# Wq, Wk and Wv read as rows in memory order, 256 KB a transfer, with the normalised x in the same order of channels

## The diff under test

Wq, Wk and Wv are read in chunks of 128 consecutive rows of memory, 256 KB each, one row of 2 KB to a partition, so partition j of chunk c now holds input channel 128(j mod 4) + 32c + j div 4. To match, the normalisation writes its row with the channels in that order (it reads x with a stride), so that a transposed chunk has the same channels on its partitions. ln1's gain and bias are read into a tile of their own, in the same order, by eight transfers of 32 x 4 single elements on ScalarE's queue, ahead of the transfer of all columns. Wo is read as before. Wq has a semaphore for each chunk, and the lists of ScalarE, VectorE and GpSimd are reordered in some places.

```diff
--- before.py
+++ after.py
@@ -116,7 +116,9 @@
         minus_half = sb("minus_half", [P, TILES])
         spare = sb("spare", [P, 1])
         cols = sb("cols", [P, 6 * KC + FC])
-        ln1_g, ln1_b, bq, bk, ln2_g, ln2_b = (cols[:, i * KC:(i + 1) * KC] for i in range(6))
+        ln1_cols = sb("ln1_cols", [P, 2 * KC])
+        ln1_g, ln1_b = ln1_cols[:, 0:KC], ln1_cols[:, KC:2 * KC]
+        bq, bk, ln2_g, ln2_b = (cols[:, i * KC:(i + 1) * KC] for i in range(2, 6))
         b1_cols = cols[:, 6 * KC:]
         stats, moments = sb("stats", [P, 2, NT, 6]), sb("moments", [P, 2, NT, 2])
         var_eps, rstd = sb("var_eps", [P, 2, NT]), sb("rstd", [P, 2, NT])
@@ -227,7 +229,7 @@
 
         x_loaded = [sem(f"x{t}_loaded") for t in range(NT)]
         wq_split = [sem(f"wq{c}_split") for c in range(KC)]
-        wq_loaded, w_loaded = [sem(f"wq{c}_loaded") for c in range(2)], [None] + [sem(f"w{c}_loaded") for c in "kvo"]
+        wq_loaded, ln1_cols_loaded, w_loaded = [sem(f"wq{c}_loaded") for c in range(KC)], sem("ln1_cols_loaded"), [None] + [sem(f"w{c}_loaded") for c in "kvo"]
         w_hi_done = [sem(f"w{c}_hi_done") for c in "qkvo"]
         w_split = [None] + [sem(f"w{c}_split") for c in "kvo"]
         mask_loaded, cols_loaded, bv_loaded, bo_loaded, b2_loaded = (
@@ -272,6 +274,12 @@
 
         @block.sync
         def _(sp):
+
+
+            def load_rows(i, c, loaded):
+                rows = wqkvo[i].rearrange("p c h -> (p c) h")
+                sp.dma_start(w_raw[i][:, c], rows[c * P:(c + 1) * P]).then_inc(loaded, 16)
+
             def load_w1(n):
 
                 if n == 1:
@@ -290,15 +298,20 @@
                     sp.wait_ge(tile_done[NT - 1], n - 1)
                 sp.dma_start(w2_raw[n % 2][:, :, :], w2[n]).then_inc(w2_loaded[n % 2], 16)
 
-            for half in range(2):
-                for t in range(2 * half, 2 * half + 2):
-                    sp.dma_start(x[:, t, :], x_tiles[t]).then_inc(x_loaded[t], 16)
-                chunks = slice(2 * half, 2 * half + 2)
-                sp.dma_start(w_raw[0][:, chunks], wqkvo[0][:, chunks]).then_inc(wq_loaded[half], 16)
-            sp.dma_start(w_raw[1][:, :, :], wqkvo[1]).then_inc(w_loaded[1], 16)
+            sp.dma_start(x[:, 0, :], x_tiles[0]).then_inc(x_loaded[0], 16)
+            sp.dma_start(x[:, 1, :], x_tiles[1]).then_inc(x_loaded[1], 16)
+            load_rows(0, 0, wq_loaded[0])
+            load_rows(0, 1, wq_loaded[1])
+            sp.dma_start(x[:, 2, :], x_tiles[2]).then_inc(x_loaded[2], 16)
+            sp.dma_start(x[:, 3, :], x_tiles[3]).then_inc(x_loaded[3], 16)
+            load_rows(0, 2, wq_loaded[2])
+            load_rows(0, 3, wq_loaded[3])
+            for c in range(KC):
+                load_rows(1, c, w_loaded[1])
             for t in range(TILES, NT):
                 sp.dma_start(x[:, t, :], x_tiles[t]).then_inc(x_loaded[t], 16)
-            sp.dma_start(w_raw[2][:, :, :], wqkvo[2]).then_inc(w_loaded[2], 16)
+            for c in range(KC):
+                load_rows(2, c, w_loaded[2])
             sp.dma_start(bv_all[:, :], rows_dram[0].partition_broadcast(P)).then_inc(bv_loaded, 16)
             sp.dma_start(bo_all[:, :], rows_dram[1].partition_broadcast(P)).then_inc(bo_loaded, 16)
             sp.dma_start(mask[:, :, :], adj).then_inc(mask_loaded, 16)
...
@@ -479,19 +492,25 @@
 
         @block.scalar
         def _(act):
+            for g in range(2):
+                for c in range(KC):
+                    act.dma_start(ln1_cols[c:P:KC, g * KC:(g + 1) * KC],
+                                  cols_dram[:, g * KC + c].rearrange("(j p) -> p j", j=KC),
+                                  allow_slow_non_contiguous=True).then_inc(ln1_cols_loaded, 16)
             act.dma_start(cols[:, :], cols_dram).then_inc(cols_loaded, 16)
 
             def wq_hi_of(c):
-                act.wait_ge(wq_loaded[c // 2], 16)
+                act.wait_ge(wq_loaded[c], 16)
                 act.activation(w_hi[0][:, c, :], w_raw[0][:, c], ACT.Copy).then_inc(w_hi_done[0], 1)
 
             def weight_hi(i):
-                act.wait_ge(w_loaded[i], 16)
+                act.wait_ge(w_loaded[i], 16 * (KC if i < 3 else 1))
                 act.activation(w_hi[i][:, :, :], w_raw[i][:, :, :], ACT.Copy).then_inc(w_hi_done[i], 1)
 
             def first_hi(half, k):
                 tokens = slice(half * HALF, (half + 1) * HALF)
                 if half == 0 and k == 0:
+                    act.wait_ge(ln1_cols_loaded, 32 * KC)
                     act.wait_ge(cols_loaded, 16)
                 act.wait_ge(t_done, KC * half + k + 1)
                 act.activation(nxT_hi[0][:, k, tokens], first_t[k][:, tokens], ACT.Identity, scale=ln1_g[:, k:k + 1],
@@ -607,8 +626,8 @@
 
             act.wait_ge(filled, 2)
             act.activation(spare[:, :], minus_half[:, 0:1], ACT.Copy)
+            wq_hi_of(0)
             first_hi(0, 0)
-            wq_hi_of(0)
             first_hi(0, 1)
             wq_hi_of(1)
             first_hi(0, 2)
@@ -619,18 +638,18 @@
             wq_hi_of(3)
             first_hi(1, 0)
             first_hi(1, 1)
+            first_hi(1, 2)
             first_raw(1, 2)
-            first_hi(1, 2)
             first_hi(1, 3)
             first_raw(1, 3)
             weight_hi(1)
             take_q(0, 0)
-            weight_hi(2)
             take_q(0, 1)
             take_q(0, 2)
+            weight_hi(2)
+            take_q(0, 3)
+            weight_hi(3)
             affine(0, nxT_hi, nx_hi_done)
-            weight_hi(3)
-            take_q(0, 3)
             affine(0, nxT_raw, nx_done)
             take_k(0, 0)
             take_k(0, 1)
...
@@ -745,13 +764,15 @@
 
             def ln_norm(t):
                 dve.wait_ge(rstd_done[0], 1 + min(t, 2) + (t >= TILES))
-                dve.tensor_scalar(z1[t // TILES][:, t % TILES, :], x[:, t, :], moments[:, 0, t, 0:1], rstd[:, 0, t:t + 1],
+                by_rows = z1[t // TILES][:, t % TILES, :].rearrange("n (p c) -> n p c", c=KC)
+                dve.tensor_scalar(by_rows, x[:, t, :].rearrange("n (c p) -> n p c", c=KC), moments[:, 0, t, 0:1], rstd[:, 0, t:t + 1],
                                   ALU.subtract, ALU.mult).then_inc(zn_done[0], 1)
 
             def nx_raw(half, k):
 
                 tokens = slice(half * HALF, (half + 1) * HALF)
                 if half == 0 and k == 0:
+                    dve.wait_ge(ln1_cols_loaded, 32 * KC)
                     dve.wait_ge(cols_loaded, 16)
                 dve.wait_ge(nx_hi_done, KC * half + k + 1)
                 dve.tensor_scalar(nxT_raw[0][:, k, tokens], first_t[k][:, tokens], ln1_g[:, k:k + 1], ln1_b[:, k:k + 1],
@@ -910,14 +931,14 @@
             ln_eps(1, 2)
             ln_norm(0)
             ln_norm(1)
+            wq_lo_of(0)
             nx_raw(0, 0)
-            wq_lo_of(0)
             first_lo(0, 0)
             ln_stats(2)
             ln_stats(3)
             ln_aggr(2)
+            nx_raw(0, 1)
             ln_aggr(3)
-            nx_raw(0, 1)
             ln_eps(2, 4)
             first_lo(0, 1)
             first_lo(0, 2)
@@ -934,8 +955,8 @@
             first_lo(1, 3)
             ln_stats(4)
             ln_stats(5)
+            ln_aggr(4)
             ln_stats(6)
-            ln_aggr(4)
             ln_aggr(5)
             ln_aggr(6)
             ln_stats(7)
@@ -984,8 +1005,8 @@
             take_v(1, 2)
             att_lo(1, 0)
             normalise(1, 1)
+            residual(1, 0)
             take_v(1, 3)
-            residual(1, 0)
             ln2_var(4)
             ln2_lo(2)
             ln2_lo(3)
```

More of the change, by code:

```diff
@@ L437, in _ @@
             rstd_of(1, 0, 1, 1)
+            w1_lo_a(0)
+            rstd_of(1, 1, 2, 2)
             bias_x(7)
-            rstd_of(1, 1, 2, 2)
-            w1_lo_a(0)
             w2_lo_of(1)
@@ L443, in _ @@
             rstd_of(1, 2, 3, 3)
+            rstd_of(1, 3, 4, 4)
             fill_neg(3)
-            rstd_of(1, 3, 4, 4)
             rstd_of(1, 4, 5, 5)
@@ L448, in _ @@
             w1_lo_s(1)
+            rstd_of(1, 5, 6, 6)
             bias_x1(4)
-            rstd_of(1, 5, 6, 6)
             t3_sum(4)
-            bias_x1(5)
             rstd_of(1, 6, 7, 7)
             t1_sum(4)
+            bias_x1(5)
             rstd_of(1, 7, 8, 8)
@@ L663, in _ @@
             take_q(1, 3)
+            ln2_hi(1)
             take_k(1, 3)
-            ln2_hi(1)
             exponent(1, 0)
@@ L694, in _ @@
             t_hi_of(2)
+            h_hi_of(1, "C11")
             gelu(0, "C12")
-            h_hi_of(1, "C11")
             h_hi_of(0, "C12")
```

## The computation

```python
nx = _layernorm(x, ln1_g, ln1_b)             # x: 128 x 64 x 512
q = (nx @ Wq + bq).reshape(B, S, 8, 64)      # k, v alike with Wk, Wv
scores = jnp.einsum('bqhd,bkhd->bhqk', q, k) / 8
attn = softmax(where(adj[:, None], scores, -1e9))
x = x + (attn @ v).reshape(B, S, 512) @ Wo + bo
nx = _layernorm(x, ln2_g, ln2_b)
return x + gelu(nx @ W1 + b1) @ W2 + b2      # W1: 512 x 2048
```

## Where the time went without the edit

| | |
|---|---|
| time, median of 3 runs | 293.48 us (292.9 to 293.65) |
| the profiled execution's own time | 293.44 us |
| its span, slowest core (core 2) | 292.1 us; all cores 290.1 to 292.1 us |
| PE busy | 280.7 us, 96% of the span |
| DVE, ACT, POOL busy | 158.9, 144.0, 131.3 us |
| chain that ended last | PE 89%, DMA 3%, DVE 2%, issue 2% |
| waits of PE after 20 us | 1.8 us: one of 1.5 us for the softmax, one of 0.3 us for `h_lo` |
| DMA packets | 6,218, 17.99 MB |
| granted TensorE clock, from 0 to 8 us / 10 to 14 us / 18 us on | 1.00 / 0.50 / 1.00 |

### One profiled run, no edit

One profiled execution on the slowest core, in us unless ns is written; L12 is line 12 of the kernel. 1 busy time (PEld: TensorE's weight loads), 2 busy tenths in 40 slices (PEclk: granted clock), 3 DMA queues, 4 the chain that ended last, 5 costly groups with the idle time before them and its releaser, 6 DMA issues.

```text
span 292.1 us, 5242 instructions; the slowest of 8 cores (290.1 to 292.1 us)
## 1 busy us (share of the span) xinstructions
PE 280.7 (96%) x1785; PEld 233.4 (80%) x1785; DVE 158.9 (54%) x227; ACT 144.0 (49%) x223; POOL 131.3 (45%) x103
## 2 busy tenths in 40 slices
PE   3899999999999799999999999999999999999994
PEld 3799888888888688878888888888888888888884
DVE  2798597844528999667636244153242342432463
ACT  2664941753551377677746363464354354542400
POOL 1315551195705105754596914736556358153000
PEclk9599999999999999999999999999999999999999
DMA  5997000400021000000204003003021030020034
GB/s 115 332 307 266 3 0 2 144 2 2 0 52 60 2 0 2 3 0 1 72 2 144 0 2 144 1 3 143 0 69 78 0 145 0 2 73 0 2 114 174
DMA packets 6218, 17.99 MB, mean 62 GB/s; under 512 B 816, under 2 KB 1200, under 8 KB 5808
## 3 DMA queue, kind: packets, MB, share of 16 engines
q1 hardware_dynamic: 6048, 17.63, 18.0%
q10 hardware_dynamic: 144, 0.02, 0.0%
HBM read 15.55 MB, written 2.10 MB: 60 GB/s over the span
## 4 chain that ended last, share of the span: by engine, by line
PE 89%; DMA 3%; DVE 2%; issue 2%; POOL 1%; ACT 1%; DVEq 0%; ACTq 0%; POOLq 0%; SPq 0%
PE lin L89 8%; PE lin L91 8%; PE lin L90 7%; PE ps_out L89 5%; PE ps_r L89 5%; PE ps_r L90 5%; PE ps_r L91 5%; PE ps_out L90 5%; PE ps_out L91 5%; PE ps_x L89 5%; PE ps_x L91 5%; PE ps_x L90 5%; PE ps_z L91 3%; PE ps_z L90 3%; PE ps_z L89 3%; PE lin L1096 2%
## 5 line engine op out<-in xcount | busy, mean ns | idle before, releaser
L876 DVE TENSOR_TENSOR x<-ps_r,x 128x512 f32<-128x512 f32 x30 | 20.8, 692 | 57.8 <-PE ps_r L91 57.8
L406 POOL TENSOR_TENSOR w_lo<-w_lo_raw,w_hi 128x1024 fp32r<-128x1024 f32 x7 | 17.0, 2426 | 33.2 <-ACT w_hi L555 33.2
L584 ACT ACTIVATE snaps<-ps_x 128x512 f32<-128x512 f32 x21 | 12.5, 598 | 37.9 <-PE ps_x L91 37.9
L866 DVE TENSOR_TENSOR h_lo<-h_lo_raw,h_hi 128x512 fp32r<-128x512 f32 x32 | 24.1, 759 | 12.6 <-ACT h_hi L606 12.5
L599 ACT ACTIVATE h_lo_raw<-h_lo_raw,cols 128x512 f32<-128x512 f32 x21 | 15.2, 723 | 22.0 <-DVE h_lo_raw L861 22.0
L89 PE MATMUL ps_out<-w_hi,h_lo 128*128 128x512 f32 x64 | 25.0, 390 | 0.3 <-DVE h_lo L866 0.3
L91 PE MATMUL ps_out<-w_hi,h_hi 128*128 128x512 f32 x64 | 24.9, 389 | 0.0
L90 PE MATMUL ps_out<-w_lo,h_hi 128*128 128x512 f32 x64 | 24.9, 389 | 0.0
L89 PE MATMUL ps_r<-w_hi,h_lo 128*128 128x512 f32 x60 | 23.5, 391 | 0.0
L90 PE MATMUL ps_r<-w_lo,h_hi 128*128 128x512 f32 x60 | 23.4, 390 | 0.0
L91 PE MATMUL ps_r<-w_hi,h_hi 128*128 128x512 f32 x60 | 23.4, 389 | 0.0
(11 more groups left out here) (189 smaller groups left out, 771.5 us busy)
## 6 DMA issues: line engine op xcount, KB each, us to landing
w_lo_raw<-in_w SPq DMA_DIRECT2D x16, 512.0 KB, 4.2
x<-in_x SPq DMA_DIRECT2D x8, 256.0 KB, 9.5
out<-x SPq DMA_DIRECT2D x7, 256.0 KB, 2.1
wq_lo_raw<-in_wqkvo SPq DMA_DIRECT2D x2, 512.0 KB, 8.6
wk_lo_raw<-in_wqkvo SPq DMA_DIRECT2D x1, 1024.0 KB, 11.2
wv_lo_raw<-in_wqkvo SPq DMA_DIRECT2D x1, 1024.0 KB, 13.9
wo_lo_raw<-in_wqkvo SPq DMA_DIRECT2D x1, 1024.0 KB, 16.5
bv_all<-in_rows SPq DMA_DIRECT2D x1, 256.0 KB, 13.9
```

The source lines that it names most:

```text
L406: pool.tensor_tensor(w1_lo[n % 2][:, 4:8], w1_raw[n % 2][:, 4:8], w1_hi[n % 2][:, 4:8].bitcast(F32), ALU.subtract).then_inc(w1s_split, 1)
L584: act.activation(snaps[:, j], ps_x[:, :], ACT.Copy).then_inc(snap_done[j], 1)
L866: dve.tensor_tensor(lo, raw, hi.bitcast(F32), ALU.subtract).then_inc(h_split[c], 1)
L876: dve.tensor_tensor(x[:, tile], acc_bank(n, tile), x[:, tile], ALU.add).then_inc(acc_added, 1)
```

## A guess before measuring

PE was taken to bound the kernel, so changes in the first 11 us go almost whole into the end: -0.64 + 0.7 + 1.0 = about +1.1 us, giving 294.6 us, range 292.5 to 298.5.

## Timing with the edit

New time over old: 1.0227, so slower.

| | before | after |
|---|---|---|
| time, median | 293.33 us (292.9 to 293.65) | 299.93 us (299.59 to 300.4) |
| ratio | | 1.0227, 95% interval 1.0206 to 1.0248 |
| span of the profiled execution, slowest core | 292.1 us | 298.0 us |
| ScalarE's first hi part starts, by core | 8.62 to 9.64 us, median 9.1 | 14.85 to 16.14 us, median 15.4 |
| PE waits in all, by core | 5.7 to 7.7 us | 11.4 to 12.9 us |

(The before column has four runs here, one more than ahead of the prediction.) The kernel became 6.6 us slower. The first hi part comes 6.3 us later by the medians of the cores, and PE waits 4.1 to 6.9 us more on each of them. So nearly all of the loss lies ahead of 17 us.

What follows compares the result with a forecast made beforehand.

Steps and rivals of the forecast that it cites:

- What bounds the kernel: Whole kernel: PE, busy 280.7 of 292.1 us, waits 1.8 us in all from 20 us on; start changes reach the end.
- The issues on ScalarE's queue: Start: eight tiny transfers ahead of the columns, 0.41 us an issue, columns issued 3.3 us later, at 4.35 us.
- The landing of gains and columns: Before the first hi part: columns land at 8.15 us if undisturbed, 1.3 us early; +1.0 us estimated for late landing.
- several us late: Start: gains could land this late if tiny pieces take turns with 2 KB ones; it stretches the range upwards.
- The price of the pieces: DMA engines at the start: 1,024 four-byte pieces at 14 ns each hold each engine for 0.9 us.
- The first tile of x: Head of the start chain: lands 0.7 us later, its part of the 0.9 us the pieces hold each engine.
- The rounding of Wq: First chunk, before PE starts on Q: moves ahead of the first hi part into ScalarE's idle time, -0.64 us.

## Afterwards

### Why the prediction missed

The main cause of the 6.6 us is that the first use of ln1's gain and bias waited for a transfer that stood behind eight small ones. The eight transfers of 0.5 KB for gain and bias and the one of all columns shared ScalarE's queue, each waited for its turn beside SP's full queue, and the last landed at 16.0 us. Without the eight the kernel took 293.51 us instead of 299.93 us.

**What bounds the kernel: right.** The prediction said that PE has almost no slack after 20 us, so what the start loses would go into the end. The first hi part came 6.3 us later, and the time rose by 6.6 us.

**The issues on ScalarE's queue: mis-sized.** They were priced at 0.41 us each, the columns' own issue in the kernel before, which put the columns at 4.35 us. One of the eight took 0.63 us (median), and the columns were issued at 6.52 us. By itself that costs next to nothing: with the eight kept, but SP's queue held after its fourth transfer, an issue still took 0.63 us and the columns were issued at 6.42 us; they landed at 9.36 us, and the first hi part started when it does without small transfers.

**The landing of gains and columns: this step failed, and it is the main cause.** The prediction took 3.8 us from issue to landing and added 1.0 us. The columns took 9.48 us, and where the sum had +1.0 us the first hi part came 6.3 us later. The eight small transfers and the columns stood in one queue, SP's queue stood beside it full of 256 KB transfers, and each of the nine had to wait while the DMA engines served the other queue. From 5 to 13 us the two queues put through 1,045 and 1,013 packets; at 144 packets to a transfer, large or small, that is 7 transfers each, 1.1 us for one of the 0.5 KB transfers. Taking the eight out brought 299.93 us back to 293.51 us; adding the eight alone to the kernel before gave 304.77 us against 292.94 us; holding SP's queue back made the columns land 2.94 us after their issue (the kernel took 298.69 us even so, as the loads that were held came late). That the eight cost more in the kernel before fits the 512 KB and 1 MB transfers that ran beside them there, but no run changes the size alone. The prediction had this possibility in a sentence on the upper range, "several us late", but gave it no term in the sum, and the range ended at 298.5 us.

The page "DMA: Bandwidth & Descriptors" of the Trainium skill, section Queues, rings and completion order, says that each DMA engine goes round the queues that have work, a packet of several descriptors at a time. Its packet is a group, while the packets counted in these traces go with the single pieces (144 for 128 pieces). The runs agree that the turn is a group: with eight transfers of 32 pieces, at 48 packets each, in place of those of 128, 557 and 185 packets passed in the same 4 us, which is 3.9 transfers on either queue, and not piece for piece. How large a group is they do not settle: with four transfers of 256 pieces it was 2.7 transfers of SP's queue to 2.1 of ScalarE's.

**The price of the pieces: the wrong quantity.** The prediction's 0.9 us took 14 ns a packet from the columns' share of busy time. Busy time is how long a packet holds an engine. Here what counted was how long it stood in line, and busy shares do not hold that: from 5 to 13 us the small packets had 7 to 8% of the engines' time and needed all 8 us.

**The first tile of x, forecast 0.7 us late: it was not.** Its statistics began at 3.68 to 4.80 us by core after, at 3.95 to 4.96 us before. x stood in SP's queue, and one small transfer in front of it holds it up little. With the 1,024 pieces in one transfer it was the second tile of x that was held back, to 9.68 us.

**The rounding of Wq, forecast 0.64 us off the chain: right in itself, and given back.** PE's wait for it, 0.58 to 1.80 us by core before, went. But the normalisation, which reads x with a step of 512 bytes now, took 0.79 to 0.88 us for 0.55 us, twice ahead of the first transposes and twice ahead of the next ones. The prediction had it unchanged at 0.56 us. Without the small transfers the rest of the change makes the kernel 0.2% slower (1.0011 to 1.003), where -0.64 us had been forecast; its first hi part started at 9.8 us by the median of the cores, 9.1 us before. No run separates the strided read from the rest of this. The page "SBUF — State Buffer" of the Trainium skill, section Door 1, speaks of lines of 16 bytes, with a penalty for each access that moves on to another line; a step of 512 bytes does so at every element, and 0.80 us instead of 0.55 us agrees in direction.

### What to carry to other kernels

A small transfer costs its place in the queue far more than its bytes. Count the transfers ahead of the one that is needed first, and price each by the turn that the other queue takes (here 1.1 us beside 256 KB transfers). Have the host lay the few values out as they are used, in the one transfer that is there anyway: that brought the kernel back to 293.51 us. Putting what is needed first at the head of the queue should help too, but was not tried. When a change takes work off the chain ahead of a saturated PE, look at every instruction whose access pattern it alters: 0.25 us more on each of four normalisations stood against the 0.6 us won.

### What the hardware showed unexpectedly

- The wait grew with what the other queue moved: behind the eight small transfers the columns landed 9.48 us after their issue beside 256 KB transfers, 11.21 us beside those of 256 KB to 1 MB, and 2.94 us with the other queue held.
- The time of an issue varies: 0.41 us for the columns as the only transfer of ScalarE's queue, 0.63 us for one of the eight small ones, whether SP's queue issued beside it or had been held since 3.2 us, and 0.49 us for one of 256 pieces. In the kernel before with the eight added, one issue took 2.00 us, beside SP's issue of the 1 MB transfer of Wk. What sets it is open.
- GpSimd's inverse deviation for one tile took 1.03 us beside a strided normalisation and 0.76 us beside a plain one. That the one slows the other is an inference from their overlap; no run separates them.
